# Graph attention edges sorted by destination column: banded lists, destination rows by products, far edges compacted by the sort

### What does this kernel compute?

```
src, dst = edge_index            # 262144 random pairs in 0..16383, plus one loop per token (M = 4096)
e     = leaky_relu(a_src[src] + a_dst[dst])
ee    = exp(e - segment_max(e, dst)[dst])
alpha = ee / (segment_sum(ee, dst)[dst] + 1e-16)
agg   = segment_sum(h[src] * alpha, dst)
```

### What does the change do?

Keys are now ordered by destination column first: (t * 128 + p) * 4096 + src + 1. A near key is positive, a far edge gets a negative key -(256 dst + its number + 1), a dropped one 0. One sort per segment of 11 rounds keeps 88 of them: near ones first, behind them the dropped (their key is 0), and far ones. `farhi` and `farlo` are cut out of these 8 x 88 = 704 entries, so there are 44 far steps in place of 128. `sort_list` makes 20 rounds over 8 x 32 near keys. Since a list is sorted by column, edge c of every partition lies in a band of 16 columns that begins at `LOWEST[c]`, a constant.

In a block, POOL gathers source rows only (four buffers). ACT's one-hots (three buffers) are turned by PE (`turn_hots`), copied back by ACT (`keep_turned`), and multiplied by the band of `dtab` (`get_dst`), which gives for each edge the destination rows of its 16 columns in PSUM. DVE multiplies, takes the maximum, masks the right column, and writes `spread` of 16 x 20 numbers per edge with five instructions per block; PE adds them to the bands (one product where the band lies in one bank, two where it crosses). If any limit (near edges, kept edges, band) is broken, a flag makes all lists void and `run_rest` takes all 256 blocks; for the counted input no limit is broken. Further: `combine` is four instructions of 64 elements that multiply and add at once; `cut_expert` moves from the first expert stage to the second, with its loads and stores; the small plan behind the first expert stage is dropped, and `plan_lists` stands in L1.

The core of the diff (the code for the unlisted case, the declarations and the waits on renamed semaphores are left out):

```diff
-NEAR_ROUNDS = 5
-NEAR_LIST = NSEG * NEAR_ROUNDS * TOP
+SEG_ROUNDS = 11
+SEG_KEPT = SEG_ROUNDS * TOP
+SEG_NEAR = 32
+NEAR_LIST = NSEG * SEG_NEAR
+FAR_LIST = NSEG * SEG_KEPT
+GONE = -1.0e9
+FAR_LEAST = -float(NODES * SEG)
-SHORT_BLOCKS = 24
-SURE_BLOCKS = 20
-SHORT_ROUNDS = SHORT_BLOCKS // NG
+LIST_BLOCKS = 20
+LISTED = LIST_BLOCKS * BLK
+WIN = 16
+LIST_SHORT, LIST_LONG = 112, 162
+LOWEST = [min(W - WIN, max(0, round(16 * (max(0.0, 1 - (c + 0.5) / LIST_SHORT) + max(0.0, 1 - (c + 0.5) / LIST_LONG)) - 9.5)))
+          for c in range(LISTED)]
+GATHERS = 4
+HOTS = 3
...
-FAR_STEPS = EPP // FARB
+FAR_STEPS = FAR_LIST // FARB
...
+def far_steps(k):
+
+    return range(FAR_STEPS * k // LIST_BLOCKS, FAR_STEPS * (k + 1) // LIST_BLOCKS)
+
+
+def run_rest(eng, flag, block):
+
+
+    with eng.If(flag > 0):
+        with eng.Fori(0, NBLK) as b:
...
+            sp.wait_ge(tables_out, 1)
+            sp.dma_start(src_rows.rearrange("(p t) k -> p (t k)", p=P), stab.rearrange("p t k -> p (t k)")).then_inc(src_stored, 16)
+            sp.dma_start(dst_rows.rearrange("(p t) k -> p (t k)", p=P), dtab.rearrange("p t k -> p (t k)")).then_inc(tables_out, 16)
             sp.wait_ge(arena_free, 1)
...
-            sp.wait_ge(tables_out, 1)
...
+                cols = slice(g * SEG, (g + 1) * SEG)
+                    st(v.tensor_scalar(segnear[:], esrc[:, cols], float(NODES - 1), None, ALU.is_lt))
+                    st(v.scalar_tensor_tensor(segnear[:], edst[:, cols], float(NODES), segnear[:], ALU.is_lt, ALU.mult))
+                    st(v.tensor_scalar(segint, edst[:, cols], W - 1, None, ALU.bitwise_and))
+                    st(v.scalar_tensor_tensor(segdst[:], segint, float(NODES - 1), edst[:, cols], ALU.mult, ALU.add))
...
+                    st(v.scalar_tensor_tensor(segdst[:], segdst[:], float(NODES // W), esrc[:, cols], ALU.mult, ALU.add))
+                    st(v.scalar_tensor_tensor(keys[:, cols], segdst[:], 1.0, segnear[:], ALU.add, ALU.mult))
+                    st(v.scalar_tensor_tensor(segdst[:], edst[:, cols], -float(SEG), counted[:], ALU.mult, ALU.add))
+                    st(v.scalar_tensor_tensor(farkeys[:, cols], segnear[:], 0.0, segdst[:], ALU.is_equal, ALU.mult))
+                    st(v.tensor_tensor(seg[:], keys[:, cols], farkeys[:, cols], ALU.add))
+                rounds = (range(0), range(0), range(0, 2), range(2, 4), range(4, 5), range(5, 7), range(7, 9), range(9, SEG_ROUNDS))[e]
+                for r in rounds:
+                    at = g * SEG_KEPT + r * TOP
+                    sort_round(seg[:], farsorted[:, at:at + TOP], GONE)
+
+            def cut_beside(g, e):
+                if e == 3:
...
+                kept = farsorted[:].rearrange("p (g n) -> p g n", g=NSEG)
+                st(v.tensor_scalar(nearlist.rearrange("p (g n) -> p g n", g=NSEG), kept[:, :, 0:SEG_NEAR], 0.0, None, ALU.max))
+                for r in range(LIST_BLOCKS):
+                    sort_round(nearlist, shortlist[:, r * TOP:(r + 1) * TOP], 0.0)
...
+                st(v.tensor_scalar(far_t[:, 0], farsorted[:], -1.0, -1.0, ALU.mult, ALU.add))
...
+            def plan_lists():
...
-                    tg = T[:, g * GT:(g + 1) * GT, :]
                     v.wait_ge(down_done, u + 3)
-                    v.tensor_tensor(comb[:, e % 2], ps[4 + e % 2][:, 0:GT * C].rearrange("p (t c) -> p t c", t=GT),
-                                    bc(gst[:].rearrange("p (t e) -> p t e", t=GT)[:, :, e:e + 1], [P, GT, C]),
-                                    ALU.mult).then_inc(comb_done, 1)
-                    v.wait_ge(comb_done, u + 3)
-                    st(v.tensor_tensor(tg, tg, comb[:, e % 2], ALU.add))
+                    v.wait_ge(comb_done, u + 2)
+                    for j in range(GT):
+                        xt = T[:, g * GT + j, :]
+                        ins = v.scalar_tensor_tensor(xt, ps[4 + e % 2][:, j * C:(j + 1) * C], gate[:, g * GT + j, e:e + 1], xt,
+                                                     ALU.mult, ALU.add)
+                    ins.then_inc(comb_done, 1)
 
...
-            v.sem_inc(arena_free, 1)
...
+            def add_block(k):
+
+                half, gs, cols = k % 2, gsrc[:, k % GATHERS], slice(k * BLK, (k + 1) * BLK)
+                v.tensor_tensor(wmask[:, half], bc(iotaW[:, 0:WIN].unsqueeze(1), [P, BLK, WIN]),
+                                bc(within[:, cols].unsqueeze(2), [P, BLK, WIN]), ALU.is_equal).then_inc(mask_made, 1)
+                far = far_steps(k)
+                for n in far[:1]:
+                    count_far(n)
+                v.wait_ge(src_in[k % GATHERS], 16 * BLK * (k // GATHERS + 1))
+                for h in range(2):
+                    cs = slice(h * BLK // 2, (h + 1) * BLK // 2)
+                    v.wait_ge(dst_got, 2 * k + h + 1)
+                    v.tensor_tensor(ew[:, cs], ps[2 + h][:, :].rearrange("p (c w k) -> p c w k", c=BLK // 2, w=WIN),
+                                    bc(gs[:, cs, 0:8].unsqueeze(2), [P, BLK // 2, WIN, 8]), ALU.mult).then_inc(dst_used, 1)
+                v.wait_ge(dst_used, 2 * k + 2)
+                v.tensor_tensor(ee, ew[:, :, :, 0:4], ew[:, :, :, 4:8], ALU.max).then_inc(pairs_made, 1)
+                for n in far[1:2]:
+                    count_far(n)
+                v.wait_ge(pairs_made, k + 1)
+                v.wait_ge(mask_made, k + 1)
+                if k >= 2:
+                    v.wait_ge(block_added, k - 1)
+                shape = [P, BLK, WIN, HEADS]
+                v.tensor_tensor(spread[:, half, :, :, 16:MSG], ee, bc(wmask[:, half].unsqueeze(3), shape), ALU.mult).then_inc(weights_made, 1)
+                for n in far[2:]:
+                    count_far(n)
+                v.wait_ge(weights_made, k + 1)
+                for h in range(HEADS):
+                    ins = v.tensor_tensor(spread[:, half, :, :, h * HK:(h + 1) * HK],
+                                          bc(gs[:, :, 8 + h * HK:8 + (h + 1) * HK].unsqueeze(2), shape),
+                                          bc(spread[:, half, :, :, 16 + h:17 + h], shape), ALU.mult)
+                ins.then_inc(spread_made, 1)
...
+            v.sem_inc(arena_free, 1)
...
-            experts(2, X)
+            experts(2, X, cut_beside)
...
-            experts(0, cut_expert)
+            experts(0)
...
+            def make_hots(k):
+
+                if k:
+                    s.wait_ge(hot_made, k)
+                if k >= HOTS:
+                    s.wait_ge(block_added, k - HOTS + 1)
+                for c in range(BLK):
+                    s.activation(offset[:, c], iotaP[:], ACT.Square, bias=places[:, k * BLK + c:k * BLK + c + 1]).then_inc(offset_made, 1)
+                s.wait_ge(offset_made, (k + 1) * BLK)
+                s.activation(onehot[:, k % HOTS], offset, ACT.Relu, bias=ones[:, 0:1], scale=-1.0).then_inc(hot_made, 1)
+
+            def keep_turned(k):
+
+                for h in range(2):
+                    s.wait_ge(hot_turned, 2 * k + h + 1)
+                    if k >= 2:
+                        s.wait_ge(dst_got, 2 * k - 3 + h)
+                    s.activation(hotT[:, k % 2, h * BLK // 2:(h + 1) * BLK // 2].rearrange("p c q -> p (c q)"), ps[h][:, :],
+                                 ACT.Copy).then_inc(hot_kept, 1)
...
+            s.wait_ge(lists_ready, 1)
+            for k in range(2):
+                make_hots(k)
+            for k in range(LIST_BLOCKS):
+                keep_turned(k)
+                if k + 2 < LIST_BLOCKS:
+                    make_hots(k + 2)
...
-            experts(2)
+            experts(2, cut_expert)
...
+            def turn_hots(k):
+                t.wait_ge(hot_made, k + 1)
+                for h in range(2):
+                    if k:
+                        t.wait_ge(hot_kept, 2 * k - 1 + h)
+                    for c in range(BLK // 2):
+                        ins = t.transpose(ps[h][:, c * P:(c + 1) * P], onehot[:, k % HOTS, h * BLK // 2 + c], ident[:])
+                    ins.then_inc(hot_turned, 1)
+
+            def get_dst(k):
+                for h in range(2):
+                    t.wait_ge(hot_kept, 2 * k + h + 1)
+                    if k:
+                        t.wait_ge(dst_used, 2 * k - 1 + h)
+                    for c in range(BLK // 2):
+                        at = LOWEST[k * BLK + h * BLK // 2 + c]
+                        ins = t.matmul(ps[2 + h][:, c * WIN * DSTW:(c + 1) * WIN * DSTW], hotT[:, k % 2, h * BLK // 2 + c],
+                                       dtab[:, at:at + WIN, :].rearrange("p w k -> p (w k)"), start=True, stop=True)
+                    ins.then_inc(dst_got, 1)
+
+            def add_block(k):
+                t.wait_ge(spread_made, k + 1)
+                for c in range(BLK):
+                    at = LOWEST[k * BLK + c]
+                    for h in range(2):
+                        first, last = max(at, h * 16), min(at + WIN, h * 16 + 16)
+                        if first < last:
```

(26 more changed lines are left out.)

380 lines of the change are left out of this document (189 added, 191 removed).

### What did one profiled run look like?

How to read it: one execution, slowest core, us unless ns; L and a number is a source line. 1 busy time by engine, 2 the same in 40 slices (tenths; PEclk the granted TensorE clock), 3 DMA queues, 4 the chain that set the end, 5 groups by cost and what they waited for, 6 DMA issues and landing times. The chain is left out here.

```text
span 1491.5 us, 17658 instructions
## 1 busy us (share of the span) xinstructions
PE 1040.7 (70%) x5396; PEld 676.2 (45%) x5396; DVE 1067.2 (72%) x2095; ACT 484.8 (33%) x872; POOL 552.3 (37%) x541
## 2 busy tenths in 40 slices
...
DMA packets 46674, 63.25 MB, mean 42 GB/s; under 512 B 31697, under 2 KB 35665, under 8 KB 46097
## 3 DMA queue, kind: packets, MB, share of 16 engines
q1 hardware_dynamic: 30480, 53.77, 12.0%
...
## 5 line engine op out<-in xcount | busy, mean ns | idle before, releaser
L1845 PE MATMUL ps<-Y 128*128 128x128 bf16 x1024 | 258.3, 411 | 4.4 <-DVE Y L1182 4.4
L1853 PE MATMUL ps<-arena 128*128 128x320 f32 x640 | 207.6, 453 | 34.0 <-DVE arena L1221 34.0
...
L1969 POOL DMA_INDIRECT hS<-src_rows,hS x160 | 177.5, 1109 | 59.1 <-issue 48.5
L1845 PEld LDWEIGHTS ps<-Y 128*128 128x128 bf16 x1024 | 147.7, 146 | 102.7 <-issue 17.7
L1670 PEld LDWEIGHTS ps<-dn,hS 128*128 128x128 f32 x1280 | 177.8, 215 | 19.8 <-ACT hS L1386 5.9
L1971 POOL DMA_INDIRECT hS<-dst_rows,hS x160 | 163.9, 1024 | 48.7 <-issue 48.7
L1670 PE MATMUL ps<-dn,hS 128*128 128x64 f32 x1280 | 176.8, 296 | 0.0
L1513 ACT ACTIVATE XC<-iotaP,hS 128x128 f32<-128x128 f32 x160 | 49.0, 389 | 377.4 <-DVE hS L1201 377.4
L1853 PEld LDWEIGHTS ps<-arena 128*128 128x128 f32 x640 | 127.3, 202 | 87.5 <-DVE arena L1221 43.7
L1386 ACT ACTIVATE hS<-ps,ub 128x512 f32<-128x512 f32 x160 | 103.1, 684 | 139.4 <-PE ps L1660 139.4
L1601 PE MATMUL ps<-arena 128*128 128x512 f16 x552 | 143.7, 384 | 0.9 <-ACT arena L1415 0.7
...
...
## 6 DMA issues: line engine op xcount, KB each, us to landing
...
hS<-src_rows,hS POOLq DMA_INDIRECT x160, 2.6
hS<-dst_rows,hS POOLq DMA_INDIRECT x160, 2.4
...
arena<-token_rows,pick_from POOLq DMA_INDIRECT x92, 2.4
```

The lines of the kernel that those rows point to most:

```text
L1845: ins = t.matmul(ps[5][:, 0:FAR_SIDE * FQ], high, low, start=False, stop=False, skip_group_check=True)
L1853: ins = t.matmul(ps[6 + k][:, 0:16 * MSG], onehot[:, half, c], spread[:, half, c, k * 16:(k + 1) * 16, :].rearrange("p w m -> p (w m)"), s ...
L1969: q.indirect_dma_start(gsrc[:, half, c], None, src_rows, bass.IndirectOffsetOnAxis(ap=ei[:, half, 0, c:c + 1].bitcast(U32), axis=0)).then_ ...
```

### How long did it take before?

| | |
|---|---|
| median of 3 runs | 1483.09 us (1475.94 to 1490.27) |
| profiled execution | 1493.23 us, span 1491.5 us |
| mean granted PE clock | 0.803 of full |
| busy: PE, DVE, ACT, POOL | 1040.7, 1067.2, 484.8, 552.3 us |
| first expert stage (DVE's first group to its last) | 110.7 to 286.0 us |
| edge stage | 505 to 968 us |
| second expert stage | 990 to 1074 us |

### What was expected?

POOL and PE together were taken to bound the edge stage, DVE to have no room left in the first expert stage. Terms 29 - 5 - 202 + 9 = -169 gave a span of 1322.5 and a median of 1314 us, range 1282 to 1378.

### What happened to the run time?

New time over old: 0.896, so faster.

The changed kernel takes **1330.99 us** (median of 4 runs, 1329.36 to 1334.21), the kernel before 1481.3 us on the same chip (1475.94 to 1490.27): ratio 0.896, 95% interval 0.892 to 0.900. The profiled execution took 1334.21 us, its span is 1332.1, 159.4 us less than before; 1314 and a span of 1322.5 were forecast.

What follows compares the result with a forecast made beforehand.

Steps and rivals of the forecast that it cites:

- a ring of PE and ACT: Edge stage: one-hots, copies, turning, rows and additions wait on each other through three buffers, 12.0 us per block.
- First expert stage, +29 forecast: First expert stage: DVE's sum grows to 25.4 us per group, beyond PE's 21, so the stage ends 29 us later.
- four take some 0.9 us: nothing gained: First expert stage: four 64-element combine instructions take about as long as two before; bounds 0.7 to 1.15 us.
- The cut (-2.0): First expert stage: the cut leaves DVE's work there, saving 2.0 us per group.
- that rival is out: Rival: the first expert stage loses the full clock as PE waits 4 of 25 us; +80 us, 1394; chance 0.06.
- L1, -5 forecast: L1: shorter sort list on DVE gives -4, with the swapped plans -5 us; bounds -8 to +3.
- Edge stage, -202 forecast: Edge stage: 20 blocks paced at 12.0 us end it at 765.5 us instead of 967.9, -202 us.
- then at half clock until the engine has been busy for a while: Edge stage start: PE runs two rounds at half clock with 6.5 us more each, 13 us.
- with the turn doubled: Edge stage bound: each turning record needs two, 35 us where 17 were counted; stage change -190 us.
- PE stays at half clock through the edge stage: Rival, edge stage: rounds of 18.7 us at half clock, end 119 us later, 1433; chance 0.07.
- POOL as the bound: Rival, edge stage: every gather waits for a DVE instruction, 1.93 us each; +60 us, 1374; chance 0.10.
- Second expert stage, +9 forecast: Second expert stage: the cut ahead of the last combine, about half of 2.0 us hidden, adds 9 us over 8 groups.

Runs made afterwards that it cites:

- e4: Changed kernel with the first expert stage's combine as two instructions of 256 elements instead of four of 64: 1352.0 us, ratio 0.905.
- e2: Changed kernel with four buffers of one-hots in place of three: 1316.0 us, ratio 0.881.
- e1: Changed kernel with ACT copying the turned one-hots of a block before making the next block's one-hots: 1322.9 us, ratio 0.886.
- e7: e2 with the eight products of every far step issued three times (counts come out wrong): 1489.8 us, one run.
- e9: e2 with only four of the eight products of each far step issued (counts come out wrong): 1286.2 us, one run.
- e3: Changed kernel with the second expert stage's cut moved between the first two combines of the next group: 1329.8 us, ratio 0.892.
- e5: e2 and e3 together, with the next group's gates staged behind a group's second combine: 1286.2 us, ratio 0.863.
- e10: e2 with the next group's gates staged behind the second combine, the cut left where the change put it: 1276.7 us, ratio 0.858.

### Why was the prediction right, and where its steps failed?

The forecast (1314, range 1282 to 1378, faster 0.95) named the mechanism that came: gathers halved, far work cut to a third, the stage then paced by a ring of PE and ACT. By its own steps:

*First expert stage, +29 forecast, +17.5 measured.* DVE bounds it, as said (e4). The failing term is `combine`: "four take some 0.9 us: nothing gained". Counted from start to next start over five groups of each trace, a combine went from 0.97 us to 0.80, 1.4 us per group. The six added sort rounds cost 6.65 us and not 7.4, since a round is 1.16 us on average, where it was 1.22. The cut (-2.0) and the key work (-1.0) came as said. With the group of before, 21.7 us, this closes: 21.7 - 1.4 + 6.65 - 3.0 = 24.0, as measured. The forecast started from 21, which hid 0.7 us of these errors. (Its 8 x 25.4 from 110.7 ends at 313.9, not 315.) The stage kept the full clock from its second group on, so that rival is out.

*L1, -5 forecast, -6.2 measured.* Right.

*Edge stage, -202 forecast, -188.7 measured.* PE's terms were right at the full clock: the block of e2, 10.7 us with two far steps, is the 11.2 of the forecast with 2.2. Additions 4.47 (4.5 forecast), turning 1.06 per 8, rows 1.95 per 16. The ring was there too, but closer: its "12.0" is 11.5 at the full clock (13.16 less the 1.65 of a fall, and one block without a fall has 11.52). What failed is the sentence "then at half clock until the engine has been busy for a while", with 13 us at the start and none later. The start cost nothing of the kind (the first two additions are 13.09 us apart, like most others), and the clock fell in most blocks instead, 16 times in 20. 19 distances of 13.17 are 250 us where 19 x 12.0 + 13 = 241 were forecast; the last additions ran at half clock too (6.66 us, 4.5 forecast), and the rest is handovers at both ends (1.4 us from the last addition to DVE's copy, 0.1 before). That the bound "with the turn doubled", -190, fits is luck: the turning does last 1.9 us, but only where it falls into half clock, and by the ring's own term (0.4 us a block) the bound would have been near -194. DVE's sum counts seven instructions of 512 elements where the listing has eight; with eight it is 8.1 us, inside the 7.9 to 8.2 given, and nothing hung on it.

The rival "PE stays at half clock through the edge stage" looked at the right thing with the wrong size: 0.85, not 0.50. Its reason, "the far steps are many short bursts", does not hold as it stands: in bursts of eight they left the clock at 0.99, and it fell once they stood together. I had argued the rival away by "PE here works 11.2 of 12 us, so by it the clock would stay up". The page named there, "TensorE: Matmul & The Clock Gate" of the Trainium skill, Part 1, also tells of a kernel whose short, frequent idle moments made the clock swing; the waits of 0.64 us in the trace of after fit that, and e1 and e2 bear it out in part (0.88 to 0.91 and 0.92). By the busy time that the profile shows, e7 should not fall, and it has 0.74: there the measurement decides, unless the far stretches hold the idle time of the estimate above.

*POOL as the bound* did not come: a gather takes 1.02 + 0.30 us (1.37 forecast), POOL waited 19.8 us for its buffers, and e9 shows that the gathers are next in line, at 10.4 us per block. What failed in that rival is that every gather waits. In the changed kernel the 47 gathers with no DVE instruction beside them last 0.94 us (0.953 at most), and so do the 34 that meet the product of L1228, which reads PSUM and SBUF. Of the other 79, beside instructions with two SBUF inputs, 38 last over 1.0 us (mean of the 79 1.10, longest 1.95). The Trainium skill, "SBUF — State Buffer", rules on the port pair, would have gathers wait for DVE's instructions with two SBUF inputs; the trace agrees on which gathers are late, but only a quarter of all are, and the mean is 1.02. The gathers began 6.4 us behind the reduction and not 11, since their lists were long made (they waited for the stored table, 6.0 us).

*Second expert stage, +9 forecast, +18.1 measured.* Of this, 0.92 us per group is the cut ahead of the last combine (7.4; half of 2.0 was forecast, so this is the +9 within 2 us). The other 11 us are a loss that I did not look for: I read "PE runs at half clock here" from one window, 1000 to 1015 us, and missed that the last groups of the kernel before ran at up to the full clock. In the changed kernel the clock no longer rose. It didn't in e3 either, with a wait of 0.24 us at the gate turn, but did before with 0.40, and in e5 and e10, which have none; what decides it is open. e5 and e10 give back all 18 us and 10 or 18 more.
